# Ten tables looked up by matrix products, 64 gathers, and pair copies that begin at half of the last gram stage

### What does this kernel compute?

```python
e = jnp.stack([tbl_0[ids[:, 0]], ..., tbl_25[ids[:, 25]]], axis=1)
combined = jnp.concatenate([dense_features[:, None, :], e], axis=1)
interactions = jnp.einsum('bfd,bgd->bfg', combined, combined)
z = interactions[:, iu, ju]                      # the pairs above the diagonal
h = jnp.concatenate([z, r_dense_features], axis=1)
h = jnp.maximum(h @ W_top1 + b_top1, 0.0)        # 479 -> 512
h = jnp.maximum(h @ W_top2 + b_top2, 0.0)        # 512 -> 256
y = h @ W_top3                                   # 256 -> 1
```

### What was edited?

Tables 24 and 25 leave the lookups and are gathered, so there are 10 units in place of 12 and 64 gathers in place of 56, in 17 turns in place of 16. The turns are spread anew over the program, and the last group of the last tile is cut in two turns of two blocks. In the first unit VectorE builds all four one-hot chunks ahead of the low parts. For the last tile a semaphore is raised at half of the gram stage, and the first half of the lower pair copies waits only for that. One small buffer is shared.

```diff
-MATMUL_TABLES = [1, 8, 14, 17, 18, 19, 20, 21, 22, 23, 24, 25]
+MATMUL_TABLES = [1, 8, 14, 17, 18, 19, 20, 21, 22, 23]
...
-DVE_CHUNKS = [4, 3, 4, 3, 4, 3, 4, 3, 4, 3, 4, 3]
+DVE_CHUNKS = [4, 3, 4, 3, 4, 3, 4, 3, 4, 3]
...
-TURNS = [(0, 0, 4), (0, 4, 8), (0, 8, 12), (0, 12, 14), (1, 0, 4), (1, 4, 8), (1, 8, 12), (1, 12, 14), (2, 0, 4), (2, 4, 8), (2, 8, 12), (2, 12, 14), (3, 0, 4), (3, 4, 8), (3, 8, 12), (3, 12, 14)]
+TURNS = [(t, first, first + GROUP) for t in range(TILES) for first in range(0, GATHERS, GROUP)]
+TURNS[-1:] = [(TILES - 1, GATHERS - GROUP, GATHERS - 2), (TILES - 1, GATHERS - 2, GATHERS)]
...
-TURNED_BEHIND = [[], [], [0], [1], [], [2], [3], [], [4], [], [], [5]]
+TURNED_BEHIND = [[], [], [0], [1], [2], [3], [4], [5], [], [6]]
...
             # gram(t), TensorE
+                    if t == TILES - 1 and n == LANE // 2 - 1:
+                        last.then_inc(gram_half_done, 1)
                 last.then_inc(gram_done, 1)
...
             gram(0)
             look_up_rest(LOOKUPS - 2)
-            turn(6)
+            turn(7)
             look_up_rest(LOOKUPS - 1)
-            turn(7)
...
             turn(15)
+            turn(16)
             layer3(2)
             gram(3)
...
             # VectorE
+                between = HALF_CHUNKS if u == 0 else 2
                 for b in range(SIDE):
-                    for c in (range(2), range(2, DVE_CHUNKS[u]))[b]:
+                    for c in range(DVE_CHUNKS[u])[:between] if b == 0 else range(DVE_CHUNKS[u])[between:]:
...
+            def last_pairs_out(t):
+                dve.wait_ge(gram_half_done, 1)
+                dve.wait_ge(hid1_done, CHUNKS1 * (t - 1))
+                for q in (0, 1):
+                    bring_out_under(nc.vector.tensor_copy, t, q, 0, LANE // 2)
+                dve.wait_ge(gram_done, t + 1)
+                for q in (0, 1):
+                    bring_out_under(nc.vector.tensor_copy, t, q, LANE // 2).then_inc(under_out_v, 1)
+                for q in (0, 1):
+                    dve.wait_ge(under_out_v, 2 * t + q + 1)
+                    last = bring_out_over(nc.vector.tensor_copy, t, q)
+                last.then_inc(pairs_out_v, 1)
...
+            turned_out(6)
             pairs_out(0)
-            turned_out(6)
...
             turned_out(14)
+            turned_out(16)
             relu2(2)
-            pairs_out(3)
+            last_pairs_out(3)
...
             # ScalarE: the same for its two quarters
-                if u == 9:
+                if u == UNITS - 3:
...
-            pairs_of(3, 2)
-            pairs_of(3, 3)
+            last_pairs_out(3)
```

More of the change, by code:

```diff
@@ L114, in dlrm_tower @@
         distance = sb("distance", [P, SIDE, BATCH])
-        first_ids_i = sb("first_ids_i", [SPREAD, BATCH], i32)
         first_ids = sb("first_ids", [SPREAD, BATCH], fp32r)
@@ L129, in dlrm_tower @@
         hid2 = sb("hid2", [P, CHUNKS2, P])
-        y_sb = sb("y_sb", [1, BATCH])
+        y_sb = sb("y_sb", [SPREAD, BATCH])
+        first_ids_i = y_sb.bitcast(i32)
         turn_ps = [ps(f"turn_ps{n}", [P, GROUP, P]) for n in range(2)]
@@ L179, in dlrm_tower @@
         gram_done = sem("gram_done")
+        gram_half_done = sem("gram_half_done")
         under_out_v = sem("under_out_v")
@@ L224, in _ @@
             sp.wait_ge(y_out, TILES)
-            sp.dma_start(out, y_sb[:, :]).then_inc(stored, 16)
+            sp.dma_start(out, y_sb[0:1, :]).then_inc(stored, 16)
             sp.wait_ge(stored, 16)
@@ L467, in bring_out_turned, with bring_out_columns, bring_out_under @@
                         turn_ps[k % 2][:, 0:end - first, :].rearrange("p f (a b) -> p f a b", b=BLOCK))
-        def bring_out_columns(copy, t, q, g, lanes, columns):
+        def bring_out_columns(copy, t, q, g, lanes, columns, n0=0, n1=LANE):
             first, a, b = columns
             first += FEATURES * (q % BESIDE)
-            source = gram_ps[LANE * q:LANE * q + lanes, :, first:first + 2 * a]
+            source = gram_ps[LANE * q:LANE * q + lanes, n0:n1, first:first + 2 * a]
             source = source.rearrange("p n (i j) -> p n i j", j=a)[:, :, :, 0:b + 1:b]
-            to = pairs[t % 2][LANE * g:LANE * g + lanes, :, LANE * q:LANE * (q + 1)]
+            to = pairs[t % 2][LANE * g:LANE * g + lanes, :, LANE * q + n0:LANE * q + n1]
             return copy(to.rearrange("p (i j) n -> p i j n", j=2), source.rearrange("p n i j -> p i j n"))
-        def bring_out_under(copy, t, q):
+        def bring_out_under(copy, t, q, n0=0, n1=LANE):
             for g in range(QUAD):
-                last = bring_out_columns(copy, t, q, g, LANE, UNDER[g])
+                last = bring_out_columns(copy, t, q, g, LANE, UNDER[g], n0, n1)
             return last
@@ L667, in result_out @@
                 act.wait_ge(y_done, t + 1)
-                nc.scalar.copy(y_sb[:, bass.ts(t, P)], y_ps).then_inc(y_out, 1)
+                nc.scalar.copy(y_sb[0:1, bass.ts(t, P)], y_ps).then_inc(y_out, 1)
             def last_result_out(t):
@@ L675, in last_result_out, with last_pairs_out @@
                 act.wait_ge(y_done, t + 1)
-                nc.scalar.copy(y_sb[:, bass.ts(t, P)].rearrange("p (a b) -> p a b", b=STEP), last_y_ps).then_inc(y_out, 1)
+                nc.scalar.copy(y_sb[0:1, bass.ts(t, P)].rearrange("p (a b) -> p a b", b=STEP), last_y_ps).then_inc(y_out, 1)
+            def last_pairs_out(t):
+                act.wait_ge(gram_half_done, 1)
+                act.wait_ge(hid1_done, CHUNKS1 * (t - 1))
+                for q in (2, 3):
+                    bring_out_under(nc.scalar.copy, t, q, 0, LANE // 2)
+                act.wait_ge(gram_done, t + 1)
+                for q in (2, 3):
+                    bring_out_under(nc.scalar.copy, t, q, LANE // 2).then_inc(under_out_s, 1)
+                for q in (2, 3):
+                    act.wait_ge(under_out_s, 2 * t + q - 1)
+                    bring_out_over(nc.scalar.copy, t, q).then_inc(pairs_out_s, 1)
             pairs_of(0, 2)
```

### Where does the old version spend its time?

One profiled execution on the slowest core, in us unless ns is written; L12 is line 12 of the kernel. 1 busy time (PEld: TensorE's weight loads), 2 busy tenths in 40 slices (PEclk: granted clock), 3 DMA queues, 4 the chain that ended last, 5 costly groups with the idle time before them and its releaser, 6 DMA issues.

```text
span 114.3 us, 2683 instructions
## 1 busy us (share of the span) xinstructions
PE 105.9 (93%) x1064; PEld 92.4 (81%) x1064; DVE 73.4 (64%) x162; ACT 63.7 (56%) x149; POOL 57.6 (50%) x63
## 2 busy tenths in 40 slices
PE   4979999999999998997999999989998998995992
PEld 3637788888888886887999999969997996994990
DVE  3599599999898997989459614960099213059000
ACT  5583339659769589494159414863088431058222
POOL 2777777777776877777777777660000000000000
PEclk9999999999999999999999999999999999999999
DMA  2999997998968992378121121120000000000000
GB/s 79 283 282 381 371 356 224 312 318 266 300 149 296 324 318 64 77 211 228 49 67 46 46 72 49 46 60 14 6 0 0 0 6 0 0 6 0 0 0 1
DMA packets 7713, 15.17 MB, mean 133 GB/s; under 512 B 2067, under 2 KB 2067, under 8 KB 7702
## 3 DMA queue, kind: packets, MB, share of 16 engines
q1 hardware_dynamic: 5766, 11.29, 29.9%
q0 software_dynamic: 1792, 3.67, 11.8%
q10 hardware_dynamic: 144, 0.05, 0.2%
HBM read 15.00 MB, written 0.00 MB: 131 GB/s over the span
## 4 chain that ended last, share of the span: by engine, by line
PE 72%; DVE 15%; ACT 7%; issue 3%; POOL 1%; DVEq 0%; POOLq 0%
PE gram_ps L264 32%; PE gram_ps L322 14%; DVE pairs L475 12%; PE hid_ps L334 8%; PE hid_ps L290 4%; PE turn_ps L302 3%; ACT parts L601 2%; PE hid_ps L329 2%; PE turn_ps L334 2%; ACT onehot L618 2%; PE hid_ps L356 2%; PE hid_ps L366 2%; DVE hid L544 1%; ACT distance L615 1%; DVE onehot L519 1%
## 5 line engine op out<-in xcount | busy, mean ns | idle before, releaser
L240 POOL DMA_INDIRECT rows<-tbl,index x56 | 56.8, 1014 | 18.0 <-issue 16.8
L264 PE MATMUL gram_ps<-onehot,parts 128*128 128x512 f32 (+1 forms) x192 | 45.7, 394 | 1.6 <-ACT onehot L618 0.7
L264 PEld LDWEIGHTS gram_ps<-onehot,parts 128*128 128x128 f32 x192 | 35.1, 196 | 10.3 <-DVE onehot L519 2.0
L519 DVE TENSOR_SCALAR onehot<-ids_sb,row_id 128x1024 fp32r<-128x1024 int32 (+2 forms) x42 | 28.6, 717 | 2.6 <-PE gram_ps L264 1.8
L475 DVE COPY pairs<-gram_ps 32x128 f32<-32x128 f32 (+1 forms) x64 | 18.1, 282 | 19.0 <-PE gram_ps L322 18.0
L475 ACT COPY pairs<-gram_ps 32x128 f32<-32x128 f32 (+1 forms) x64 | 16.5, 258 | 15.6 <-PE gram_ps L322 14.6
L523 DVE TENSOR_TENSOR parts<-table_sb,parts 128x512 fp32r<-128x512 f32 x24 | 16.3, 680 | 1.1 <-ACT parts L601 1.1
L322 PEld LDWEIGHTS gram_ps<-feat 128*64 128x64 f32 x512 | 15.7, 138 | 0.9 <-issue 0.6
L322 PE MATMUL gram_ps<-feat 128*64 128x54 f32 x512 | 16.2, 222 | 0.2 <-issue 0.2
L601 ACT CAST parts<-table_sb 128x512 fp32r<-128x512 f32 x24 | 13.8, 619 | 4.3 <-PE gram_ps L264 3.8
L334 PE MATMUL hid_ps<-pairs,w_sb 128*128 128x128 f32 x112 | 14.7, 276 | 0.1
(11 more groups left out here) (43 smaller groups left out, 57.1 us busy)
## 6 DMA issues: line engine op xcount, KB each, us to landing
table_sb<-padded SPq DMA_DIRECT2D x24, 256.0 KB, 4.9
ids_sb<-ids_rows SPq DMA_DIRECT2D x5, 512.0 KB, 4.4
w_sb<-w SPq DMA_DIRECT2D x5, 256.0 KB, 3.3
rows<-tbl,index POOLq DMA_INDIRECT x56, 3.9
w_sb<-w SPq DMA_DIRECT2D x1, 512.0 KB, 5.0
dense_rows<-dense_t SPq DMA_DIRECT2D x1, 256.0 KB, 5.9
dense_sb<-dense_pair_columns SPq DMA_DIRECT2D x1, 256.0 KB, 5.4
index<-ids ACTq DMA_DIRECT2D x1, 52.0 KB, 1.8
```

The source lines that it names most:

```text
L240: pool.indirect_dma_start(rows[:, t, n, :], None, tables[f], bass.IndirectOffsetOnAxis(ap=index[:, t, f:f + 1], axis=0),).then_inc(gathere ...
L264: last = nc.tensor.matmul(lookup_bank(n), parts[u % 2][:, part, b, c * DIM:(c + 1) * DIM], onehot[u % 2][:, c, b, 0:samples(n)].rearrange( ...
L519: nc.vector.tensor_scalar(onehot[u % 2][:, c, :, 0:samples(SIDE * m)], ids_of(u, 0, samples(SIDE * m)), row_id[:, h * HALF_CHUNKS + c:h * ...
```

### How long did it take before?

| | |
|---|---|
| time, median of 3 runs | 117.07 us (117.0 to 117.4) |
| time of the profiled execution | 116.45 us |
| span of its trace | 114.3 us |
| TensorE matmul busy | 105.9 us (93%) |
| VectorE busy | 73.4 us (64%) |
| ScalarE busy | 63.7 us (56%) |
| GpSimd busy | 57.6 us (50%) |
| chain that ended last, by engine | PE 72%, DVE 15%, ACT 7%, issue 3% |

### What was expected?

TensorE, nearly without a gap, and GpSimd's gathers were both taken to bound the kernel. Terms -7.3 + 0.9 + 0.4 - 0.5 = -6.5 us, plus 0.2 for ScalarE, gave 110.8 us, range 109.8 to 112.4.

### Faster or slower?

Change in run time: -6.6%.

| | before | after |
|---|---|---|
| time, median of 4 runs | 117.03 us (116.45 to 117.4) | 109.26 us (108.89 to 109.7) |
| ratio, 95% interval | | 0.934 (0.928 to 0.940) |
| profiled execution: time, span | 116.45, 114.3 us | 108.98, 107.1 us |
| span, average of the runs | 114.5 us (17 runs) | 107.45 us (4 runs) |
| TensorE matmul busy | 105.9 us | 98.6 us |

The change makes the kernel 6.6% faster. The forecast was 110.8 us with a range of 109.8 to 112.4, so the way was right and the size too small by 1.5 us. The average span fell by 7.05 us. The time outside the span fell from 2.15 to 1.9 us in the profiled executions. It was 2.1 to 2.2 us in every run of a kernel with 12 units and 1.8 to 1.9 in every run of one with 10, those of the experiments too, so it goes with the table move; what in the move does it is not shown.

What follows compares the result with a forecast made beforehand.

Steps and rivals of the forecast that it cites:

- two lookup units, 32 products: TensorE's table lookups: removing two full units of one-hot products shortens its chain by 7.3 us.
- eight more transposes: Added on TensorE for the newly gathered tables, at 0.44 us for four: 0.9 us back.
- ScalarE's copies: ScalarE's turn copies crowd into fewer lookup units: 0.2 us added.
- The gathers keep up: GpSimd's last gather issues at 85.4 us and lands near 89.3, about when its turn is wanted, 89.5; hardly ending last.
- The way to a slower time, late gathers: Eight added gathers at their longest, last landing at 96.4 us: kernel at about 117.8 us; chance of slower 0.03.
- The copy of the last turn ahead of the layer-2 ReLU: On VectorE, ahead of the last gram stage, which waits for both: 256 columns, 0.4 us added.
- Half pair copies during the gram stage: In the tail, eight VectorE half copies of 0.23 us go ahead during the last gram stage: 0.5 us saved.
- everything behind the lookups moves ahead by what the two units take: Unless something else ends last, 6.4 us earlier after added transposes; last gram stage near 90.7 us instead of 97.1.

### Why was the prediction right on the way and wrong on the size?

The main cause of the faster time is the one forecast: two lookup units, 32 products, left TensorE's chain, which bounds the kernel. With the table move alone, the one-hot order and the last pair copies left as they were, the average span was 109.1 us against 114.5 before, 5.4 of the 7.05 us gained in all. The forecast for this part was 7.3 us for the products, less 0.9 for eight more transposes, less 0.4 for a turn copy ahead of a ReLU, less 0.2 for ScalarE's copies: 5.8 us. It holds but for 0.4 us. In the two traces the time from the first turn to the last gram stage falls by 5.56 us (from 97.12 - 20.54 to 92.17 - 21.15), and the first turn itself comes 0.61 us later with the move alone, because of the slow start told below. That the start accounts for the 0.4 us of the averages too is only argued.

Point by point:

- **The gathers keep up: right.** The last issue was put at 85.4 us and came at 84.8, and TensorE waits for no gather. The landing was taken from the median of the whole run, 3.9 us, which made it look like a tie. Late landings, with the table loads done, took 2.5 to 2.7 us, so about 1.1 us was to spare (an estimate). With two more gathers ahead of the last four, TensorE waited 0.57 us for the last one. The way to a slower time, late gathers, was a real cliff, a little less than one issue of 1.24 us away.
- **The copy of the last turn ahead of the layer-2 ReLU: right.** It was put at 0.4 us and took 0.42. From the third gram stage to the last one it was 18.34 us (97.12 - 78.78) and is 19.05 (90.47 - 71.42), 0.71 more, of which 0.22 are two transposes.
- **Half pair copies during the gram stage: right.** They were put at 0.5 us; the two traces with whole and half copies differ by 0.52 us, and a half copy took 0.21 to 0.23 us as estimated. The averages of the spans differ by 0.2 us only, within their spread.
- **The first lookup unit: left out, and this is the step that failed.** The forecast said that everything behind the lookups moves ahead by what the two units take, and counted a product at what 32 of them took in the middle of the run, 7.31 us. It gave no term to the diff's line that lets VectorE build all four one-hot chunks of the first unit ahead of the low parts. With this line alone put back, the average span was 1.2 us longer: 108.65 against 107.45 us, four runs each (107.8 to 109.2 against 107.1 to 107.9). That is most of the miss.

How one line does this: at the start TensorE's products of 512 columns follow each other every 0.43 us, and later every 0.23. In the old order VectorE subtracts a low part (0.68 us) ahead of the third chunk, and TensorE stands idle for 0.47 us near 7 us. The step to the faster pace then came at 11.9 to 13.5 us in three traces; in the new order at 10.1 to 11.7 in three. With the old order, and the wait filled by two products whose result nothing reads, the step came at 10.1 us, and the average span was 107.3 us, the whole gain, though no useful product was earlier. In the kernel before, the same filling took 0.9 us off (114.5 to 113.6). So the larger part of what the order is worth is not the wait but the slow pace that a wait at the start prolongs.

The two paces fit the two levels of TensorE's clock, 1.2 and 2.4 GHz, by their ratio of 1.9, and by the transposes and warm-up products too: the passes of 128 columns take 0.21 us at the start and 0.11 in the tail. The granted-clock rows read 1.00 for the slow stretch in every run. But six of the eight traces hold a record of the granted clock, and its first entry, at the full level, stands at the step and not at the start: at 11.93 us in the kernel before and 8.41 with its wait filled, at 13.52 us in the changed kernel with the old order put back and 10.07 with that wait filled, and at 9.96 and 11.60 in two kernels with the new order. The other two traces, that of the changed kernel among them, hold no entry at all. Ahead of the first entry nothing is recorded, and the rows then print 1.00. So the rise to the full level is on record; that the stretch ahead of it ran at the lower one is read from the starts and durations of its products. The Trainium skill's page "TensorE: Matmul & The Clock Gate", section "Single matmul latency", gives formulas for one bf16 product at either level; by them an estimate for 512 columns is 609 ns at 1.2 GHz and 379 ns at 2.4. The trace agrees within about 3%, for 32-bit products, with 628 and 389 ns.

The sum of the 1.5 us: 1.2 from the first unit; 0.3 less time outside the span, which every kernel with ten units shows and whose cause stays open; 0.35 because the forecast began at a median of 117.07 us, where seventeen later runs of the kernel before had 116.72; less the 0.4 that the move fell short. That makes 1.45, each term with a spread of some tenths.

### What carries over to other kernels?

Read the first microseconds as a stage of its own: compare what one product takes there with what it takes in the middle, and do not price work at the start by rows from the middle. Where TensorE starts slow, a wait there can cost more than its length (here 0.5 us of waiting, 1.2 to 1.4 us of span), and products that nothing reads can pay for themselves; find the step in the starts and durations, since the clock's rows may not show it. When work moves to a slower queue, measure how near its cliff is: here the room was estimated at 1.1 us, with 1.24 us from issue to issue, and two more issues did not fit.

### What did the runs show that was not expected?

- Two products that nothing reads, put into one wait of half a microsecond at the start, were worth 1.4 us in the changed kernel with the old one-hot order and 0.9 us in the kernel before, by averages of the spans.
- The time of the step to the faster pace varies from run to run with the same order of work at the start (10.1, 10.4 and 11.7 us in three traces); by the paces of 0.43 and 0.23 us, a step 1.6 us later costs about 0.75 us (1.6 x (1 - 0.23 / 0.43)). In the traces at either end the first transposes are 0.72 us apart. That is about the spread of the spans of the changed kernel, 107.1 to 107.9 us; that the step makes this spread is not shown.
- With two more gathers ahead of the last four, four of five executions had a mean granted clock of 0.984 or 0.985 and were 1.2 to 1.6 us longer than the one with 1.000. Whether TensorE's wait for a late gather near the end brought the lower clock no trace shows.
